# Row sums of the second batch: from one-column matmuls on TensorE to the accumulated output of VectorE's clamp and shift

### Which function is being tuned?

```python
def fake_quant(x, scale, zp):
    q = clip(round(x / scale + zp), 0, 255)
    return (q - zp) * scale

x = x + matmul(fake_quant(layernorm(x), s1, z1), fake_quant(ctx, s2, z2))
x = x + einsum('bsi,oi->bso', layernorm(x), w) + bias     # w unpacked from 3-bit codes
```

### Which lines change?

For the rows of the second batch the clamp and shift is now a `scalar_tensor_tensor` (min with 255, then minus c1, which is given as a tensor operand: one column broadcast along the 2048 elements) with `accum_out`, which also writes the sum of its results along the row to the column m of `rowsum`. For the first batch the clamp and shift stays a `tensor_scalar`, and its sums stay matmuls. The matmuls of step 4 (8 row tiles, 16 each), VectorE's copy of their sums and TensorE's two waits that went with them are gone.

```diff
-        sums = tpW[:, 0:2 * NT].bitcast(fp32)
+        sums = tpW[:, 0:2 * RT].bitcast(fp32)
...
-                TS(rows[:, slot], x_q, 255.0, c1, ALU.min, ALU.subtract).then_inc(u1_ready, 1)
+                if m < RT:
+                    TS(rows[:, slot], x_q, 255.0, c1, ALU.min, ALU.subtract).then_inc(u1_ready, 1)
+                else:
+                    STT(rows[:, slot], x_q, 255.0, c1.to_broadcast([P, D]), ALU.min, ALU.subtract,
+                        accum_out=rowsum[:, m:m + 1]).then_inc(u1_ready, 1)
...
-            def row_sums(b):
-                dve.wait_ge(rowsum_done, RT * (b + 1))
-                nc.vector.tensor_copy(rowsum[:, RT * b:RT * (b + 1)], sums[:, RT * b:RT * (b + 1)]).then_inc(rowsum_ready, 1)
+            def row_sums():
+                dve.wait_ge(rowsum_done, RT)
+                nc.vector.tensor_copy(rowsum[:, 0:RT], sums).then_inc(rowsum_ready, 1)
...
-                if s == NC + 1:
-                    row_sums(1)
...
-            dve.wait_ge(rowsum_ready, B)
+            dve.wait_ge(rowsum_ready, 1)
+            dve.wait_ge(u1_ready, NT)
...
-            def sum_rows(s, r):
-                b = s // NC
+            def sum_rows(r):
                 for t in range(T):
-                    last = nc.tensor.matmul(sums[:, bass.ds(RT * b + r, 1)], u1T_rows(b, r, None)[:, t * P:(t + 1) * P],
+                    last = nc.tensor.matmul(sums[:, r:r + 1], u1T_rows(0, r, None)[:, t * P:(t + 1) * P],
                                             ones_h[:, 0:1], start=(t == 0), stop=(t == T - 1))
...
-                if (s, j, i) == (NC, 0, 1):
-                    pe.wait_ge(word_link, 4)
-                    sum_rows(s, 0)
-                if s % NC == 0 and (s, j, i) != (NC, 0, 0):
-                    sum_rows(s, j * I + i)
+                if s == 0:
+                    sum_rows(j * I + i)
...
                         if s == B * NC - 1 and (j, i) == (1, 0):
                             pe.wait_ge(spread_ready, B * NC)
-                            pe.wait_ge(rowsum_ready, B)
                             pe.wait_ge(word_link, 4)
                             transpose_weights(1)
```

More of the change, by code:

```diff
@@ L911, in _ @@
             finish_x1(3, 3, 1)
-            row_sums(0)
+            row_sums()
             dve.wait_ge(normsall_loaded, 16)
@@ L1168, in _ @@
             for i in range(2):
-                sum_rows(0, i)
+                sum_rows(i)
             transpose_x(1, 1)
```

### What did one profiled run look like?

How to read it: one execution, slowest core, us unless ns; L and a number is a source line. 1 busy time by engine, 2 the same in 40 slices (tenths; PEclk the granted TensorE clock), 3 DMA queues, 4 the chain that set the end, 5 groups by cost and what they waited for, 6 DMA issues and landing times.

```text
span 963.3 us, 11749 instructions
## 1 busy us (share of the span) xinstructions
PE 928.2 (96%) x4856; PEld 433.0 (45%) x4856; DVE 519.7 (54%) x940; ACT 243.4 (25%) x164; POOL 129.6 (13%) x146
## 2 busy tenths in 40 slices
PE   0999999999999999999999999999999999999998
PEld 0445545444444444444444444444444444444443
DVE  5778783868889896928346351515335152431111
ACT  3866767434443221302011101101010010100000
POOL 0000000451000000033323313031130302000000
PEclk9999999999999999999999999999999999999999
DMA  7997887996477522147786755536465554432110
GB/s 293 400 335 262 301 292 246 316 417 261 142 167 179 125 82 50 45 164 225 189 208 212 217 159 184 140 136 161 129 171 141 181 131 129 89 76 74 46 44 33
DMA packets 129688, 172.27 MB, mean 179 GB/s; under 512 B 76144, under 2 KB 78192, under 8 KB 123376
## 3 DMA queue, kind: packets, MB, share of 16 engines
q1 hardware_dynamic: 64272, 123.49, 39.8%
q0 software_dynamic: 7296, 33.56, 10.0%
q10 hardware_dynamic: 58080, 14.68, 8.4%
HBM read 104.60 MB, written 50.33 MB: 161 GB/s over the span
## 4 chain that ended last, share of the span: by engine, by line
PE 86%; DVE 6%; ACT 3%; DMA 3%; issue 2%; SPq 0%; DVEq 0%; ACTq 0%
PE acc L1152 23%; PE acc L1150 23%; PE acc L1151 23%; PE acc L1114 14%; DMA x_scratch<-resid 2%; ACT full L459 1%; DMA W<-in_x 1%; DVE W L701 1%; PE tpA L1084 1%; DVE scratch L801 1%; PE tpB L1084 1%; DVE bn L723 1%; DVE resid L719 1%; PE psC L1107 1%; ACT W L504 1%
## 5 line engine op out<-in xcount | busy, mean ns | idle before, releaser
L1150 PE MATMUL acc<-W,yT 128*128 128x512 f16 x1024 | 388.1, 379 | 0.0
L1151 PE MATMUL acc<-W,yT 128*128 128x512 f16 x1024 | 388.1, 379 | 0.0
L1152 PE MATMUL acc<-W,yT 128*128 128x512 f16 x1024 | 388.1, 379 | 0.0
L1114 PE MATMUL acc<-W 128*128 128x512 f16 x1024 | 230.0, 381 | 0.8 <-ACT W L476 0.8
L1019 DVE SCALAR_TENSOR_TENSOR resid<-acc,drv,resid 128x512 f32<-128x512 f32 x64 | 48.1, 752 | 299.6 <-PE acc L1152 298.8
L1152 PEld LDWEIGHTS acc<-W,yT 128*128 128x128 f16 x1024 | 100.2, 98 | 120.8
L1151 PEld LDWEIGHTS acc<-W,yT 128*128 128x128 f16 x1024 | 100.2, 98 | 120.6
L1150 PEld LDWEIGHTS acc<-W,yT 128*128 128x128 f16 x1024 | 100.2, 98 | 120.5
L1114 PEld LDWEIGHTS acc<-W 128*128 128x128 f16 x1024 | 98.1, 98 | 118.8 <-issue 6.7
L459 ACT ACTIVATE full<-yT,par,drv 128x2048 int16<-128x2048 f32 x32 | 66.7, 2091 | 20.6 <-DVE W L701 13.1
L526 ACT ACTIVATE rows<-full,small 128x2048 f16<-128x2048 f32 x6 | 23.2, 3868 | 189.3 <-DMA yT<-rows 137.1
(11 more groups left out here) (136 smaller groups left out, 587.8 us busy)
## 6 DMA issues: line engine op xcount, KB each, us to landing
yT<-in_ctx SPq DMA_DIRECT2D x32, 1024.0 KB, 8.7
W<-in_x SPq DMA_DIRECT2D x16, 1024.0 KB, 11.0
x_scratch<-resid SPq DMA_DIRECT2D x64, 256.0 KB, 5.3
resid<-x_scratch SPq DMA_DIRECT2D x64, 256.0 KB, 4.1
out<-resid SPq DMA_DIRECT2D x64, 256.0 KB, 2.5
full<-x_scratch SPq DMA_DIRECT2D x6, 1024.0 KB, 7.5
scratch<-in_x POOLq DMA_DIRECT2D x24, 256.0 KB, 3.6
scratch<-x_scratch SPq DMA_DIRECT2D x6, 1024.0 KB, 6.9
```

Of the source, the lines that this page charges most:

```text
L1114: last = nc.tensor.matmul(acc[i][:, :], u1T_rows(s // NC, r, None)[:, t * P:(t + 1) * P], u2[:, s % 2, t, :], start=(t == 0), stop=(t == T ...
L1150: nc.tensor.matmul(acc[bank][:, :], yh, wh, start=(t == 0), stop=False)
L1151: nc.tensor.matmul(acc[bank][:, :], yh, wl, start=False, stop=False)
L1152: last = nc.tensor.matmul(acc[bank][:, :], yl, wh, start=False, stop=(t == T - 1))
```

### What were the times without the change?

| what | value |
|---|---|
| time, median of 3 runs | 964.02 us (963.83 to 964.43) |
| the profiled execution: its own time, its span | 965.11 us, 963.3 us |
| TensorE busy | 928.2 us (96%) |
| VectorE busy | 519.7 us (54%) |
| ScalarE busy | 243.4 us (25%) |
| VectorE busy in 120 to 140 us, in 140 to 160 us | 17.29 us, 10.83 us |
| VectorE busy in 180 to 205 us, in 205 to 230 us | 20.35 us, 17.72 us |
| mean busy share of the DMA engines in 180 to 205 us, in 205 to 230 us | 1.00, 0.99 |
| TensorE idle before the column shift (L1128) for VectorE | 3.6 us in 2 waits |
| granted TensorE clock | 1.0 of full speed throughout |

### What was predicted before the run?

The prediction took TensorE, 96% busy, as the bound, with a chain through VectorE, ScalarE and the stores almost level where the change acts. It summed 964.0 - 0.8 + 1.6 = 964.8 us, range 961.6 to 967.2 us.

### What happened to the run time?

Change in run time: +0.48%.

The changed kernel took 969.26 us (median of 5 runs, 967.08 to 970.75) against 964.02 us before. The ratio is 1.0048, with a 95% interval of 1.0037 to 1.0059: slower by about half a per cent, outside the forecast range. The profiled execution took 968.56 us with a span of 966.8 us, 3.5 us more than before; the two medians lie 5.2 us apart, so the traces show only part of the loss.

A forecast was written before the change was run, and what follows sets the result against it.

The forecast's parts named there:

- the delay ahead of the block: VectorE before 132 us: longer clamps ahead of the context block, 3.4 us delay less 1.8 us, 1.6 us more TensorE wait.
- the 0.8 us that it kept of the saving: Part of the 3.2 us taken off TensorE counted as kept at the end; the rest mostly becomes longer waits.
- The saving: TensorE between 176 and 210 us: eight groups of sixteen one-column matmuls removed, 0.40 us each, 3.2 us.
- The length of the new clamp: VectorE, 90 to 155 us: 2.3 us instead of 0.75, by doubling 1.22 us on 1024 elements; 12 us for eight.
- The sum: Whole kernel: 964.0 - 0.8 + 1.6 = 964.8 us, no change that counts; same 0.50.
- The prediction's opposite case: Stores and VectorE's chain follow TensorE: all 3.2 us kept, delay at 132 us absorbed, 960.8 us; faster 0.23.

### Why was the prediction wrong?

The main cause of the measured outcome: the eight longer clamps made VectorE late with the last context block of the fourth column step of the first batch. TensorE's wait for it grew from 0.90 to 3.43 us, its granted clock fell to half behind that wait (sixteen matmuls in 5.28 instead of 3.63 us), and the 3.2 us of matmuls taken away came back as other waits. With only the longer clamps and all the matmuls kept, the kernel was slower by a ratio of 1.0044 (968.57 against 964.12 us). With that context block moved ahead of the clamp in the changed kernel, the loss was gone (964.28 us).

Three terms of the predicted sum failed: the clock, which it put at nothing and which cost most, the delay ahead of the block, which it set 1 us too small, and the 0.8 us that it kept of the saving. Point by point:

- The saving. The prediction took 3.2 us off TensorE, expected most of it to come back as waits for VectorE's column shifts, and kept 0.8 us. The size was right: from the column sums that begin step 4 to those that begin step 5 TensorE took 28.93 us instead of 32.11, so 3.18 us were saved. Nothing of it was left: the next two steps had a new shift wait of 1.46 us and one that grew from 1.77 to 3.30, and TensorE, 3.46 us behind the trace of before at the start of step 4 (172.10 instead of 168.64 us), was 3.45 us behind at the start of step 7 (263.99 instead of 260.54). With the sums simply left out and the short clamps kept, the kernel took 964.74 us, a ratio of 1.0004 (0.9995 to 1.0014): TensorE's 96% of busy time did not make it the only bound there.
- The length of the new clamp. The prediction had 2.3 us "by doubling" an instruction of 1.22 us, which is 2.4; the trace has 2.29, so the figure used was right and its working was not. The Trainium skill, page "VectorE: DVE Perf Modes", section "The perf-mode tier table", gives 693 ns for a bf16 tensor_scalar of 2048 elements in SBUF and 2293 ns for an fp32 tensor_tensor. These are not quite the clamps' types and forms, but their 0.75 and 2.29 us lie within 9% of the first and at the second.
- The delay before step 3. The prediction said: 3.4 us of delay from two or three longer clamps, less 1.8 us of idle time in front of the block, so 1.6 us more wait. The wait grew by 2.53 us. The idle time was used up as counted; the delay that reached it was 2.54 + 1.81 = 4.35 us. Two longer clamps stood ahead of a load of x, where VectorE had waited for 3.91 us. That idle time took nothing off: the load stood in the queue behind a store that waited for VectorE, was issued 1.57 us later, and the idle time came out at 4.02 us. The 2.09 us passed on this way used up the next idle time (2.19 us), which would otherwise have absorbed the third longer clamp, and two more stood behind it. With the first three of the eight clamps short, the wait grew by only 1.18 us, what the two that were left give (3.07 - 1.81 = 1.26 us).
- The clock. The prediction had no term for it. It cost 5.28 - 3.63 = 1.65 us in the profiled execution. With the block moved ahead the wait was 1.16 us and the matmuls behind it took 3.63 us. It is also the likely reason why the changed kernel scatters from 967.08 to 970.75 us: its mean granted clock was 0.998 in the fastest execution and 0.995 in the slowest. Ten executions of the kernel with the block moved ahead bear this out: the five with a clock of 0.999 or 1.0 took 963.35 to 963.75 us, the five with 0.998 took 964.81 to 966.50. The Trainium skill, page "TensorE: Matmul & The Clock Gate", section "Part 1: The HAM clock gate", says that the engine's activity releases the throttle and that the states are 1.2 and 2.4 GHz. The stretch at 0.50 behind the wait agrees with it.
- The sum. Predicted: -0.8 + 1.6 = +0.8 us. The trace has +2.54 for the wait and +1.65 for the clock, and nothing kept: +4.2 us from the start of step 3 on. Less the 0.73 us by which TensorE had come to step 2 sooner (98.35 instead of 99.08 us, a difference that both traces have from before the first changed instruction) this is the 3.5 us by which the span grew. The medians differ by 5.2 us. The execution that gave the median had a clock of 0.996, the profiled one 0.998. In the two other traces with 0.996 (only the longer clamps; the longer clamps without accumulation) the slow stretches cost 2.7 and 3.3 us, so an estimate for the clock in the median is about 3 us in place of 1.65. The prediction's opposite case (all kept, delay absorbed) was wrong in both halves.

The accumulation is no cheap addition to a fast instruction, whichever way it is written. The two-tensor clamp took 2.28 us without the accumulated output and 2.29 with it; the one-tensor clamp took 0.75 us without and 2.34 with it. The Trainium skill, page "SBUF — State Buffer", section "Who interferes with whom", lists tensor_scalar among the operations that can use the two-port modes, but "not the form that also writes out its accumulator". The 2.34 us agree with that.

What stays open: what decides whether the clock falls. In the profiled executions of all these kernels it fell behind waits of 2.08, 2.64, 2.72, 3.38, 3.43, 3.51 and 3.99 us (before step 3 or before a column shift) and stayed up behind those of up to 1.85 us and behind 2.83, 2.86, 2.88 and 3.30 us, so the length of the wait alone does not decide it. Nor is it shown why the changed kernel kept nothing of the 3.18 us: with the context block moved ahead, the profiled execution kept 1.45 us from the start of step 4 to the last shift wait (96.91 instead of 98.36 us), which its median does not show, as the clock was lower in half of its executions. And ScalarE's rounding of the late block ended only 0.49 us before VectorE reached it; the block was moved ahead on both engines at once, so no run separates their parts.

### What carries over to other kernels?

Idle time in front of an instruction is slack only against what does not move with it. Before counting it, ask whether the load, or the other engine's work, that ends it is itself behind the engine that is to be slowed down: here 3.91 us of idle time before such a load took nothing off, while 2.19 and 1.81 us further on were used up in full. Work that cost the bounding engine 3.2 us was worth nothing here, where a second chain ran level with it, and moving that work onto the second chain cost in full; the place of one context block in two queues was worth the whole loss (ratio 1.0048 against 1.0004). Where a change lengthens a wait of TensorE by some microseconds, count the slow matmuls behind it as a risk in the sum.

### What was not expected of the hardware?

- An accumulated output on a one-tensor clamp of 2048 int16 elements turned it from 0.75 us into an instruction of 2.34 us with an accumulator read of 0.08 us.
- A wait of 2.08 us on an otherwise busy TensorE was enough, in one execution, to bring the granted clock to 0.50; another of 3.30 us was not.
